# Scores over 64 rows per head, two passes in opposite row halves, and expert weights from ScalarE's queue

**Profiler page.** One profiled execution on the slowest core, in us unless ns is written; L12 is line 12 of the kernel. 1 busy time (PEld: TensorE's weight loads), 2 busy tenths in 40 slices (PEclk: granted clock), 3 DMA queues, 4 the chain that ended last, 5 costly groups with the idle time before them and its releaser, 6 DMA issues.

```text
span 1052.7 us, 33636 instructions
## 1 busy us (share of the span) xinstructions
PE 915.3 (87%) x11098; PEld 654.5 (62%) x11099; DVE 769.0 (73%) x2255; ACT 652.9 (62%) x1409; POOL 574.5 (55%) x994
## 2 busy tenths in 40 slices
PE   0669999999999999999999999993618999999995
PEld 0446666666666666666666666651317787887884
DVE  2467888888888888888888888873574666666663
ACT  0326787778777877787778777762644454445441
POOL 6854666777767776777777765432340232233222
PEclk9979999999999999999999999996858999999998
DMA  3266555765666565655665465648022322222220
GB/s 79 54 100 124 101 96 121 125 112 107 136 112 112 109 135 111 110 100 138 120 112 109 128 118 111 118 94 237 17 110 87 94 89 82 83 92 91 80 83 9
DMA packets 158845, 109.12 MB, mean 104 GB/s; under 512 B 18420, under 2 KB 148326, under 8 KB 158710
## 3 DMA queue, kind: packets, MB, share of 16 engines
q1 hardware_dynamic: 147394, 86.26, 40.6%
q0 software_dynamic: 9504, 19.68, 6.1%
q10 hardware_dynamic: 1812, 1.44, 0.4%
HBM read 59.91 MB, written 47.20 MB: 102 GB/s over the span
## 4 chain that ended last, share of the span: by engine, by line
PE 45%; DVE 17%; POOL 13%; issue 11%; DMA 6%; SPq 4%; ACT 2%; POOLq 0%; ACTq 0%; DVEq 0%
PE misc L705 6%; PE s_bank L830 6%; PE o_bank L842 5%; PE misc L842 5%; POOL routed L550 5%; DMA Qs_all<-nmT 4%; DVE nm L1106 4%; PE o_bank L792 3%; PE t_bank L776 3%; PE t_bank L830 3%; PE misc L830 3%; PE s_bank L763 3%; SPq L420 3%; PE misc L721 2%; POOL rs L495 2%
## 5 line engine op out<-in xcount | busy, mean ns | idle before, releaser
L895 ACT ACTIVATE probs<-t_bank 128x512 f32<-128x512 f32 x384 | 228.1, 594 | 140.9 <-PE t_bank L776 138.6
L1106 DVE TENSOR_REDUCE nm<-s_bank 128x4 f16<-128x512 f32 x384 | 259.7, 677 | 32.4 <-PE s_bank L763 31.9
L623 POOL DMA_INDIRECT out_dram<-xn,tokens x70 | 72.8, 1039 | 188.4 <-DVE xn L1354 177.0
L776 PE MATMUL t_bank<-Qs_all,Ks_all 128*128 128x256 f16 x768 | 147.6, 274 | 32.2 <-DMA Qs_all<-nmT 26.6
L792 PE MATMUL o_bank<-probs,Vx 128*17 128x128 f32 x3072 | 159.0, 279 | 0.0
L763 PE MATMUL s_bank<-Ks_all,Qs_all 128*128 128x128 f16 x1536 | 150.3, 221 | 7.0 <-DVE wp L1057 5.3
L705 PE MATMUL misc<-xT,wqkv 128*128 128x256 f16 x960 | 143.5, 284 | 8.5 <-DVE qkl L1238 6.0
L763 PEld LDWEIGHTS s_bank<-Ks_all,Qs_all 128*128 128x128 f16 x1536 | 107.9, 98 | 26.4 <-issue 14.2
L705 PEld LDWEIGHTS misc<-xT,wqkv 128*128 128x128 f16 x960 | 82.6, 101 | 50.3 <-issue 25.9
L792 PEld LDWEIGHTS o_bank<-probs,Vx 128*17 128x17 f32 x3072 | 51.0, 95 | 81.5 <-issue 73.2
L853 ACT ACTIVATE xT<-misc 128x768 f16<-128x768 f16 x50 | 40.5, 810 | 88.1 <-PE misc L661 63.0
(11 more groups left out here) (177 smaller groups left out, 1923.2 us busy)
## 6 DMA issues: line engine op xcount, KB each, us to landing
Qs_all<-qk_dram SPq DMA_DIRECT2D x192, 96.0 KB
Ks_all<-qk_dram SPq DMA_DIRECT2D x192, 96.0 KB
row<-routed SPq DMA_DIRECT2D x35, 400.0 KB, 3.1
qk_dram<-qkh SPq DMA_DIRECT2D x32, 256.0 KB
qk_dram<-qkl SPq DMA_DIRECT2D x32, 256.0 KB
qk_dram<-qkh SPq DMA_DIRECT2D x32, 128.0 KB, 2.0
qk_dram<-qkl SPq DMA_DIRECT2D x32, 128.0 KB, 2.1
hb<-in_L_ffn_W_dram SPq DMA_DIRECT2D x1, 2304.0 KB, 22.8
```

Source lines behind the costliest of these rows:

```text
L776: mm = pe.matmul(t_bank[k % TBANKS][:, pp * 2 * P:(pp + 1) * 2 * P], Ks[c][:, p, b * P:b * P + P], Qs[c][:, p, :, b * P:b * P + P], start= ...
L895: nc.scalar.activation(probs[k % 4][:, :], t_bank[k % TBANKS][:, :], ACT.Exp, scale=SCALE)\
L1106: V.tensor_reduce(nm[at.par(off)][:, b, :, 2 * cc:2 * cc + 2], s_bank[k % 2][:, :].rearrange("n (a p m) -> n a p m", a=2, p=2), AX.X, ALU. ...
```

**Timings so far.**

- time, median of 3: 1054.61 us
- profiled execution, its own time: 1054.59 us
- span of the profile: 1052.7 us
- TensorE, matmul busy: 915.3 us (87%)
- TensorE, weight loads busy: 654.5 us (62%)
- VectorE busy: 769.0 us (73%)
- ScalarE busy: 652.9 us (62%)
- GpSimd busy: 574.5 us (55%)
- chain that ended last: PE 45%, DVE 17%, POOL 13%, issue 11%, DMA 6%, SPq 4%

**Task.**

```python
x = turns[input_ids]                                   # 8 per token
emb = einsum('bstp,tpd->bsd', x[..., None] ** arange(5), poly_coeffs) + pos_table
h = layernorm(emb) * ln_gamma + ln_beta
# attention on layernorm(h): two sets of Q and K, one V
attn1 = softmax(einsum('bhnd,bhmd->bhnm', q1, k1) * scale)
attn2 = softmax(einsum('bhnd,bhmd->bhnm', q2, k2) * scale)
out = einsum('bhnm,bhmd->bhnd', attn1 - lam * attn2, v1)
h = h + (out * rms(out) * norm_w) @ W_proj + b_proj
# experts on layernorm(h): top = argmax of the gate's logits
h = h + (gelu(x @ W1[top] + b1[top]) @ W2[top] + b2[top])
```

**Change tried.** Q is stored once, not twice with zeros; the zeroing of Q and the transfers that cleared row 48 go. Each score product contracts over 48 rows (maxima) or 49 rows (turned scores) of one half. A slot k takes four heads that all lie in half k % 2; the two passes of a slot have different parity, so their halves differ, and their products alternate in the instruction stream, after the waits of both. The columns of the Q and K weights are reordered to match, when the weights are split at the start. The expert weights get a tile of their own for the first matrix and are loaded from ScalarE's queue, in slot 4 of step 32.

```diff
+def head_of(k, i, depth):
+    a, b = k % 2, k // CH
+    return slice(64 * a, 64 * a + depth), 4 * (k % CH // 2) + i, slice(b * P, b * P + P)
...
-        Qs_all = sb("Qs_all", [P, 3, PAIRS, 2, GT], F16)
+        Qs_all = sb("Qs_all", [P, 3, PAIRS, GT], F16)
...
-                    for a in range(2):
-                        sp.dma_start(Qs[c][64 * a + 48:64 * a + 49, :, a, :], zrow[:, :]).then_inc(ops_in[c], 16)
...
-                if at.it is None and at.const < FIRST + 3:
-                    c = at.const - FIRST
-                    pool.memset(Qs[c].rearrange("p t a n -> p (t a n)").bitcast(F32), 0.0).then_inc(S["zero_set"], 1)
...
-                        for a in range(2):
-                            for pp in range(2):
-                                p = 2 * cc + pp
-                                mm = pe.matmul(s_bank[k % 2][:, (2 * a + pp) * P:(2 * a + pp) * P + P],
-                                               Qs[c][:, p, a, b * P:b * P + P], Ks[c][:, p, b * P:b * P + P],
-                                               start=True, stop=True)
-                        mm.then_inc(S["s_ready"], 1)
...
-                        for pp in range(2):
-                            p = 2 * cc + pp
-                            mm = pe.matmul(t_bank[k % TBANKS][:, pp * 2 * P:(pp + 1) * 2 * P],
-                                           Ks[c][:, p, b * P:b * P + P], Qs[c][:, p, :, b * P:b * P + P],
-                                           start=True, stop=True)
-                        mm.then_inc(S["t_ready"], 1)
+                    if scores:
+                        if k == 0:
+                            ge(pe, ops_in[at.par(off)], at.turned(off, 12 * 16))
+                        ge(pe, S["s_used"], at.val(off, NCH, k - 1))
+                    if turned:
+                        if k_t % CH == 0:
+                            ge(pe, nm_in[k_t // CH][at.par(off_t)], at.turned(off_t, 32))
+                        ge(pe, S["p_ready"], at.val(off_t, NCH, k_t + 1 - TBANKS))
+                    for i in range(4):
+                        if scores:
+                            rows, p, n = head_of(k, i, HD * 3)
+                            mm = pe.matmul(s_bank[k % 2][:, i * P:i * P + P], Qs[at.par(off)][rows, p, n],
+                                           Ks[at.par(off)][rows, p, n], start=True, stop=True)
+                            if i == 3:
+                                mm.then_inc(S["s_ready"], 1)
+                        if turned:
+                            rows, p, n = head_of(k_t, i, HD * 3 + 1)
+                            mm = pe.matmul(t_bank[k_t % TBANKS][:, i * P:i * P + P], Ks[at.par(off_t)][rows, p, n],
+                                           Qs[at.par(off_t)][rows, p, n], start=True, stop=True)
+                            if i == 3:
+                                mm.then_inc(S["t_ready"], 1)
...
+            def load_expert_weights():
+                act.wait_ge(S["h1_set"], STAGE // D)
+                act.wait_ge(S["small_set"], 6)
...
+                nc.scalar.dma_start(stage1[:, :, 0, :], w1[:, 0:P, :].rearrange("e p h -> p e h")).then_inc(S["ffn_in"], 16)
...
-                    V.tensor_copy(wqkv[:, :, 0, :], wst[:, :, :]).then_inc(S["wqkv_set"], 1)
-                    dve.wait_ge(S["wqkv_set"], 1)
-                    V.tensor_tensor(wqkv[:, :, 1, :], wst[:, :, :], wqkv[:, :, 0, :], ALU.subtract)\
+                    for r in range(2):
+                        for a in range(2):
+                            V.tensor_copy(by_pairs(wqkv[:, r, 0, 0:QK], a), by_fours(wst[:, r, 0:QK], a))\
+                                .then_inc(S["wqkv_set"], 1)
+                    V.tensor_copy(wqkv[:, :, 0, QK:WC], wst[:, :, QK:WC]).then_inc(S["wqkv_set"], 1)
...
-                    V.tensor_reduce(nm[at.par(off)][:, b, :, 2 * cc:2 * cc + 2],
-                                    s_bank[k % 2][:, :].rearrange("n (a p m) -> n a p m", a=2, p=2),
+                    V.tensor_reduce(nm[at.par(off)][:, b, k % 2, 4 * (cc // 2):4 * (cc // 2) + 4],
+                                    s_bank[k % 2][:, :].rearrange("n (i m) -> n i m", i=4),
```

More of the change, by code:

```diff
@@ L192, in build @@
         wgs = sb("wgs", [P, 2, 2, EXPERTS], F16)
-        zrow = sb("zrow", [PAIRS, GT], F16)
         idx = sb("idx", [P, 3, GB], I32)
@@ L279, in build @@
         stage2 = stage[:, W1N:W1N + W2N].rearrange("p (e n) -> p e n", e=EXPERTS)
-        w1f = Qs_all[:, 0:2].rearrange("p c t a n -> p (c t a n)")
+        w1f = sb("w1f", [P, EXPERTS * 4 * HIDDEN], F16)
         w2f = Ks_all[:, :].rearrange("p c t n -> p (c t n)")
-        w1s = w1f.rearrange("p (e r x h) -> p e r x h", e=EXPERTS, r=2, x=2)
+        w1s = w1f[:, :].rearrange("p (e r x h) -> p e r x h", e=EXPERTS, r=2, x=2)
         w2s = w2f.rearrange("p (e x n) -> p e x n", e=EXPERTS, x=2)
-        hid = Qs[2].rearrange("p t a n -> p (t a n)").rearrange("p (c x k n) -> p c x k n", c=2, x=2, k=HT)
+        hid = Qs_all[:, :].rearrange("p c t n -> p (c t n)")[:, 0:4 * HT * GT].rearrange("p (c x k n) -> p c x k n", c=2, x=2, k=HT)
         xe, xn_e, ysum = (xT, oT), (xn, xn3), e1
@@ L299, in build @@
         names = ("x_in_done emb_in consts_in w_in wqkv_set ones_set pads_set setup_pool ids_t ids_x ids_done "
-                 "setup_dve w_scaled small_set zero_set idx_set pw_set pw1 pw2 pw_ready f1_ready pwT_ready f2_ready "
+                 "setup_dve w_scaled small_set idx_set pw_set pw1 pw2 pw_ready f1_ready pwT_ready f2_ready "
                  "emb_set st1_set mv1_set v1_set rs1_set e1_set gm_set h0_set hb_set st2_set mv2_set v2_set "
@@ L330, in write_pads, with by_fours, by_pairs @@
                     .then_inc(S["pads_out"], 16)
+        def by_fours(cols, a):
+            return cols.rearrange("p (q a i d) -> p q a i d", a=2, i=4, d=HD)[:, :, a]
+        def by_pairs(cols, a):
+            return cols.rearrange("p (q i a d) -> p q i a d", a=2, i=4, d=HD)[:, :, :, a]
         block = ctx.enter_context(nc.Block())
@@ L351, in fixed @@
                 return value if isinstance(value, int) else sp.snap(value)
[L353 to L365, removed]
             def step(at):
-                if at.it is None and at.const == NG:
-                    expert_weights()
                 v_nm = [fixed(at.val(-1, 2, b + 1)) for b in range(GB)]
@@ L385, in step @@
                     if at.it is None and at.const + 1 < 3:
-                        sp.wait_ge(S["zero_set"], at.const + 2)
                         sp.wait_ge(S["ones_set"], at.const + 2)
@@ L410, in stack @@
                             "(p a d) n -> a d p n", a=2, d=HD)[a]
-                        sp.dma_start(Qs[c][rows, :, a, :] if side == 0 else Ks[c][rows, :, :], src)\
+                        dst = (Qs[c] if side == 0 else Ks[c])[rows, :, :]
+                        sp.dma_start(dst, src)\
                             .then_inc(ops_in[c], 16)
@@ L419, in neg_max @@
                     for a in range(2):
-                        sp.dma_start(Qs[c][64 * a + 48:64 * a + 49, :, a, cols],
+                        sp.dma_start(Qs[c][64 * a + 48:64 * a + 49, :, cols],
                                      nmT[PAIRS * a:PAIRS * a + PAIRS, cols]).then_inc(nm_in[b][c], 16)
@@ L479, in _ @@
             assert nsetup == 14
-            pool.memset(zrow[:, :], 0.0).then_inc(S["small_set"], 1)
             for c in range(3):
@@ L486, in _ @@
             pool.memset(idx[:, :, :], 0).then_inc(S["small_set"], 1)
-            pool.wait_ge(S["small_set"], 7)
+            pool.wait_ge(S["small_set"], 6)
             pool.wait_ge(S["ids_done"], 1)
@@ L699, in task @@
                     if at.it is None and at.const + off == 0:
-                        pe.wait_ge(S["wqkv_set"], 2)
+                        pe.wait_ge(S["wqkv_set"], 10)
                     t = 2 * (int(name[1]) - 4) + half
@@ L753, in step @@
                     off, k = chunk_of(slot, LAG_S)
-                    if at.active(off):
-                        c, b, cc = at.par(off), k // CH, k % CH
+                    off_t, k_t = chunk_of(slot, LAG_T)
+                    scores, turned = at.active(off), at.active(off_t)
+                    if scores:
                         if k == 0:
-                            ge(pe, ops_in[c], at.turned(off, 14 * 16))
+                            ge(pe, ops_in[at.par(off)], at.turned(off, 12 * 16))
@@ L872, in load_constants @@
                 assert n == CONSTS
+            def load_expert_weights():
+                act.wait_ge(S["h1_set"], STAGE // D)
+                act.wait_ge(S["small_set"], 6)
+                nc.scalar.dma_start(routed[EXPERTS * CAP:ROWS].rearrange("(p j) w -> p j w", j=2), row[3][:, :, :])\
+                    .then_inc(S["pads_out"], 16)
+                nc.scalar.dma_start(stage1[:, :, 0, :], w1[:, 0:P, :].rearrange("e p h -> p e h")).then_inc(S["ffn_in"], 16)
+                for r in (0, TAIL):
```

(18 more changed lines are left out.)

**After the run.** The edit cost 0.57% of the run time.

The changed kernel takes 1058.18 us (median of 12 runs, 1054.34 to 1064.75) against 1052.97 us for the kernel before in the same runs: ratio 1.0057, 95% interval 1.0038 to 1.0076. The change makes it slower by 5 us (4 to 8 by the interval). The profiled execution took 1064.75 us, span 1062.8 us; it is the longest of the twelve, 6.6 us above their median.

A forecast was written before the change was run, and what follows sets the result against it. TensorE was taken to set the attention step, with VectorE limiting the gain. From 1054.6 us it took 38 for overlap, 10 for the queue and 1 for the start, giving 1006 us, range 978 to 1038.

The forecast's parts named there:

- The 38 us expected of the overlap: Attention slots: half of the 77 us from running both score passes at once over 384 slots, counted as won.
- TensorE sets the step before the change: Attention steps, 100 to 700 us: TensorE sets the pace of about 20 us a step, busy 97.13 of 100 us.
- The halves work at once: Score products in attention slots: maxima and turned products in opposite halves of the array's rows would overlap, if the halves allow.
- The pair of passes falls from 0.44 to about 0.24 us a slot: TensorE's maxima and turned scores in each attention slot: overlap saves near 0.2 us a slot, 77 us over 384 slots.
- the 0.2 us of the prediction: Attention slots: TensorE time saved per slot by overlapping the two score passes, 77 us in 384 slots if nothing else limits.
- Half of it counts, because VectorE is busy 87 of 100 us: Attention steps: VectorE allows at most 13% of about 650 us and slots couple engines, so 38 of 77 us count.
- The rival named as the strongest way to the slower side: Attention scores: no overlap, serial weight loads, bank waits costing 19 us against 10 won: 1064 us; slower given chance 0.05.
- 10 us from the queue: End of attention: expert weights leave SyncE's queue, shortening TensorE's 17.3 us wait for the negative maxima; 10 us won.

**Why the prediction was wrong: the overlap came, but its price was not in the sum.**

**What decided.** The 38 us expected of the overlap came to nothing, and the 8 us that the new queue for the expert weights wins alone (1045.05 against 1053.46 us) were lost as well. In the regular steps TensorE got about 0.9 us a step lighter, and the step got no shorter, because VectorE's results then came late: with the row maxima taken over half of the keys, the changed kernel took 1031.35 us, 27 us less, and the kernel before only 4 us less. The rest was lost at the two ends of the attention, where the scores of both passes now stand behind the waits of either. The profiled executions, split at the first nmT copy of a step (the copy of the negative maxima on ScalarE), in us:

| | before | changed | queue alone | joined waits, all rows |
|---|---|---|---|---|
| start to the first copy | 77.0 | 78.2 | 77.6 | 77.5 |
| first 4 steps | 77.0 | 82.8 | 77.1 | 81.3 |
| next 22 steps | 463.6 | 463.1 | 463.4 | 471.4 |
| next 5 steps | 96.4 | 103.8 | 96.0 | 99.6 |
| from there to the end | 338.7 | 334.8 | 330.3 | 341.9 |
| span | 1052.7 | 1062.8 | 1044.3 | 1071.7 |

One execution each, and that of the changed kernel is 6.6 us above its median, so its losses are shown on the long side. Much of them are single waits in front of the scores: gaps of 4.3 and 1.8 us in the first four steps, 2.2 and 2.8 us in the five later ones. The last is named as the wait for the negative maxima's small transfer, and the others stand where that transfer is due. "Joined waits, all rows" is the kernel before with one edit: the two passes of scores wait together and their products are mixed, as the overlap needs it, but nothing overlaps. That took 1072.59 against 1053.85 us, 19 us more. It loses 4.3 and 3.3 us at the places where the changed kernel loses 5.8 and 7.4, so a good part of the loss at the ends comes with the new order; and it loses 7.8 us in the 22 steps between, which the half rows win back, up to where VectorE stops them. Multiplying the measured ratios, 0.9923 for the queue and 1.0167 for the joined waits gives 1.0089; the whole change measured 1.0057, so the overlap with half rows is left with a factor of 0.9968, some 3 us. That is an estimate: it takes the parts as independent, which no run tests.

**"TensorE sets the step before the change": right.** With VectorE's reduction cut to 64 of 128 keys the kernel before took 1049.63 against 1053.46 us, only 4 us less. VectorE had slack then. TensorE had a little too: with the maxima products alone on half rows, 81 us more work for it, the kernel took 53 us more.

**"The halves work at once": right.** Both products of a pair start within 0.01 us, and pairs follow at 0.055 us.

**"The pair of passes falls from 0.44 to about 0.24 us a slot": the term that was mis-sized.** It fell to 0.31 to 0.33 us in the chain. The first pair counts 0.16 us in the chain, the others 0.05. The extra 0.11 us is the change of arrangement: when only the maxima products were put on 48 rows, with nothing to overlap, they rose from 0.22 to 0.33 us, the untouched full-row products behind them from 0.22 to 0.32 us, and the time from 1053.85 to 1107.34 us. Where a full-row task stands before the scores, as in most slots, the changed kernel has one such change more than before; the change to the products with V, which lie in column groups, was there already. Start times show both sides: from a slot's first score product to its first product with V it is 0.53 us in the median slot before and 0.33 us after, the 0.2 us of the prediction, but five projection products in front of them hold the array 0.67 us in place of 0.55. Over a whole step, measured with VectorE relieved in both kernels, the saving is 20.42 - 19.55 = 0.87 us, or 28 us over 32 steps in place of 77. The change more per slot is the greatest part of what is missing; the joined waits are another, 0.47 us a step there.

**"Half of it counts, because VectorE is busy 87 of 100 us": too kind.** The median step did not move, 20.76 and 20.77 us. From 180 to 600 us TensorE waited 39.8 us for VectorE's results (the maxima, the residual rows, the low halves of Q and K), where before the same three came to 4.7 as far as they are listed. Cutting VectorE's reduction in the changed kernel gave 27 us, in the kernel before 4. A share of 87% looked like 13% of room, but VectorE works a fixed list, and single pieces of it are late long before it is full.

**The rival named as the strongest way to the slower side** came out near the measured time, 1064 us, by luck. It had the halves not overlap and the weight loads run one after another, and neither happened. Its 0.05 us a slot, 19 us, for scores that also wait for the turned pass's bank is the same sum as the 19 us of the joined waits, but not the same thing: in the median step those cost 0.26 us, 0.02 us a slot, and the rest lies elsewhere. What it had right is that joined waits cost something. The forecast itself put them at nothing, because they were tied to a failure of the overlap; the two are independent. The other joined wait, for the small transfer of the negative maxima, stands in neither.

**"10 us from the queue": right in size.** The queue change alone gave 8 us, and TensorE's longest wait for the negative maxima fell from 17.3 to 5.6 us. In the whole change that wait is 3.6 us, but the last full step took 19.1 us where it took 16.5, and the mean granted clock from 700 to 820 us was 0.60 where it was 0.74.

**My first explanation fell too.** After the result I held that VectorE and GpSimd alone set the step of the changed kernel and that TensorE's load no longer mattered. Issuing every pair of score products twice, 84 us of added work for TensorE, cost 40 us. So TensorE's room in the changed kernel is only about half of that work; behind it TensorE sets the step again.

**What stays open.** No run has half rows with the waits apart, so how much of the 19 us the changed kernel itself pays is inferred from the full-row run. Nor does any run separate the joined waits from the mixing of the products, or the wait for the bank from the wait for the small transfer. The clock is a rival that no run rules out for the loss at the ends: every execution of the changed kernel had a lower mean (0.921 to 0.941) than any of the 21 of the kernel before that were timed beside the experiments (0.949 to 0.962), and whether that is cause or effect of the slower ends was not tested.

**What to carry to other kernels.**

Before packing small products side by side, count how often the instruction stream goes between full-row and packed products: at 0.11 us a change, four pairs that save 0.22 us give back half. Grouping more of them, or placing them next to other half-row work, should lower that; no run here tried it. Two passes that run at once also wait at once, for everything that either needs; price that apart, with the waits joined and nothing else changed. When one engine at 97% is relieved and the next stands at 87%, shorten the second engine's work in a trial run (4 us gained before the change, 27 after); that says more than the 13% between. And compare the two ends of a pipeline apart from its regular steps: here the median step was equal, and the loss was all outside it.

**What was unexpected of the hardware.**

The 0.11 us of a change of row arrangement is paid by products that were not touched: 128-row products went from 0.22 to 0.32 us a group because 48-row products stood before them. Score products behind a task over 40 rows started 0.10 us sooner by the same edit.

The changed kernel also lost time in the first steps. The chain from 78 to 101 us has a gap for which the profile names no releaser, and the lower clock behind it:

```profile
89.31 0.65 PE misc L695 x5
...
90.29 4.28 issue
...
95.73 1.18 PE misc L695 x5
```

The same five products take 0.65 us at 2.4 GHz and 1.18 us at 1.2 GHz (granted clock 1.00 and 0.50 in these stretches). That step took 22.98 us, the one before the change 18.55. The run with joined waits and full rows has such a gap of 1.9 us in the same steps and a step of 21.73 us. Gaps of this kind over 0.9 us stand in all four kernels that have the joined waits and in none of the four others, so they come with the new order of instructions, not with half rows.

Their place tells more. All six of 0.4 us or more in the changed kernel before 700 us, 11.3 us together, stand in the second slot after a step's second nmT copy. In that slot the turned scores of the kernel before wait for the small transfer of the negative maxima, 1.3 us at most before 700 us; with joined waits the maxima scores stand behind it too. The gap of 1.84 us at 115.85 us ends 4.56 us after the transfer's issue began; two issues take 1.55 us there, and a transfer of the kernel before was 3.01 us in flight, which also makes 4.56. The long gap ends 6.49 us after. So the gaps read as the wait for this transfer. That is a reading of the traces; no run takes the wait away.
